# Transposes one quad ahead, layer 3 in the other dot bank, subtractions from PSUM, a ring of 19 rows and one gathered selected field

**Profiler page.** The page is one execution under the profiler, slowest core; times in us unless marked ns, Lnnn a source line. Parts: engine busy times, 40 slices in busy tenths (PEclk is TensorE's granted clock), DMA queues, the critical chain, the costliest instruction groups (busy, mean ns, idle before and its releaser), DMA issues.

```text
span 567.2 us, 19509 instructions
## 1 busy us (share of the span) xinstructions
PE 516.1 (91%) x7304; PEld 493.7 (87%) x7304; DVE 375.0 (66%) x804; ACT 271.6 (48%) x405; POOL 403.0 (71%) x419
## 2 busy tenths in 40 slices
PE   0567998999999999999999999999999999899797
PEld 0456897999899998999989998999989999799786
DVE  1375976677666866757766776767767577566753
ACT  0444554544554363645544445544635355454652
POOL 6787877777777777767777677767777777767710
PEclk9998999999999999999999999999999999999999
DMA  8999343444434444434444444334444444344310
GB/s 174 267 240 283 88 130 110 116 123 125 124 108 121 135 117 121 119 105 125 126 114 115 117 113 128 112 107 125 117 122 115 115 125 124 103 109 109 112 31 1
DMA packets 37956, 70.49 MB, mean 124 GB/s; under 512 B 13815, under 2 KB 21134, under 8 KB 37862
## 3 DMA queue, kind: packets, MB, share of 16 engines
q0 software_dynamic: 19824, 54.16, 34.1%
q1 hardware_dynamic: 12250, 9.83, 7.4%
q10 hardware_dynamic: 5788, 5.25, 4.0%
HBM read 69.20 MB, written 0.01 MB: 122 GB/s over the span
## 4 chain that ended last, share of the span: by engine, by line
PE 86%; POOL 4%; issue 3%; ACT 2%; DMA 2%; DVE 1%; DVEq 0%
PE sel_ps L448 30%; PE gram_ps L388 21%; PE tr_ps L357 16%; PE gram_ps L410 9%; POOL rows L343 4%; PE gram_ps L420 4%; DMA rows<-in_tbl,ids_sb 2%; PE gram_ps L428 1%; PE gram_ps L399 1%; ACT emb_t L568 1%; PE sel_ps L388 1%; PE tr_ps L410 1%; PE tr_ps L388 1%; DVE emb_t L568 0%; ACT dots L583 0%
## 5 line engine op out<-in xcount | busy, mean ns | idle before, releaser
L343 POOL DMA_INDIRECT rows<-in_tbl,ids_sb x413 | 402.3, 974 | 137.6 <-issue 124.1
L448 PE MATMUL sel_ps<-onehot,sel_high 125*128 125x256 f32 x736 | 186.9, 293 | 5.0 <-issue 2.4
L448 PE MATMUL sel_ps<-onehot,sel_low 125*128 125x256 f32 x736 | 180.1, 283 | 0.0
L568 ACT COPY emb_t<-tr_ps 128x512 f32<-128x512 f32 (+1 forms) x112 | 121.5, 1089 | 100.7 <-PE tr_ps L357 93.0
L448 PEld LDWEIGHTS sel_ps<-onehot,sel_high 125*128 125x128 f32 x736 | 141.1, 192 | 11.0 <-issue 8.4
L568 DVE COPY emb_t<-tr_ps 128x512 f32<-128x512 f32 (+1 forms) x112 | 118.9, 1063 | 36.6 <-PE tr_ps L357 35.6
L448 PEld LDWEIGHTS sel_ps<-onehot,sel_low 125*128 125x128 f32 x736 | 141.6, 192 | 0.0
L357 PE MATMUL tr_ps<-ident,rows 128*128 128x128 f32 x826 | 114.9, 281 | 27.3 <-DMA rows<-in_tbl,ids_sb 27.3
L388 PEld LDWEIGHTS gram_ps<-emb_t 128*64 128x64 f32 x3840 | 115.7, 138 | 15.0 <-issue 13.6
L388 PE MATMUL gram_ps<-emb_t 128*64 128x62 f32 x3840 | 120.8, 223 | 7.8 <-ACT emb_t L568 4.3
L662 DVE TENSOR_SCALAR onehot<-sel_ids,row_numbers 125x256 fp32r<-125x256 int32 x336 | 100.5, 367 | 35.3 <-PE sel_ps L448 34.0
(11 more groups left out here) (50 smaller groups left out, 172.5 us busy)
## 6 DMA issues: line engine op xcount, KB each, us to landing
fetched<-in_tbl SPq DMA_DIRECT2D x896, 1.0 KB
rows<-in_tbl,ids_sb POOLq DMA_INDIRECT x413
sel_raw<-in_tbl SPq DMA_DIRECT2D x6, 896.0 KB
sel_ids<-in_ids_by_field ACTq DMA_DIRECT2D x40, 128.0 KB
w_sb<-in_W_top SPq DMA_DIRECT2D x1, 1024.0 KB, 23.3
sel_raw<-in_tbl SPq DMA_DIRECT2D x6, 104.0 KB
dots_t<-in_ids_by_field SPq DMA_DIRECT2D x4, 128.0 KB, 12.8
w_sb<-in_W_top SPq DMA_DIRECT2D x1, 512.0 KB, 24.1
```

The lines of the kernel that those rows point to most:

```text
L343: pool.indirect_dma_start(out=rows[:, slot, :], out_offset=None, in_=tables[f], in_offset=bass.IndirectOffsetOnAxis(ap=ids_sb[:, t, f:f + ...
L448: last = nc.tensor.matmul(sel_ps[j % 2][:, h, :], table[:, i, c, h * P:(h + 1) * P], onehot[:, c, :], start=(c == 0 and table is sel_high) ...
L568: copy(emb_t[t % PAIR][:, h, :, first:first + count].rearrange("p (g s) f -> p f s g", s=QUAD), tr_ps[h][g % 2][:, 0:count, :].rearrange(" ...
```

**Starting point.**

| what | before |
|---|---|
| median of 3 runs | 569.84 us (564.45 to 569.88) |
| profiled execution, its span | 568.89 us, 567.2 us |
| TensorE busy (share of the span) | 516.1 us (91%) |
| GpSimd busy | 403.0 us (71%) |
| VectorE, ScalarE busy | 375.0 us (66%), 271.6 us (48%) |
| TensorE's waits for gathered rows | 27.3 us, 5 waits, all in the first 110 us |
| GpSimd's waits for a free ring row | 11.0 us, 14 waits |
| last gather begins | 540.3 us |

**Task.**

```python
e = jnp.stack([tbl_f[ids[:, f]] for f in range(32)], axis=1)   # 2048 x 32 x 256
dots = jnp.einsum('bnd,bmd->bnm', e, e)
z = dots[:, iu, ju]                                            # i < j: 496 of them
h = jnp.concatenate([z, dense_ctx], axis=1)                    # 512
h = jnp.maximum(h @ W_top1 + b_top1, 0.0)                      # 512
h = jnp.maximum(h @ W_top2 + b_top2, 0.0)                      # 256
y = h @ W_top3                                                 # 1
```

**Change tried.** The lines that matter, the rest left out:

```diff
-RING = 13
+RING = 19
-GATHERED = (2, 0, 0, 0, 0, 0, 0, 0)
+GATHERED = (2, 0, 0, 1, 0, 0, 0, 0)
+SPLIT_PIECES = 4
...
-    quad_sems = RING // QUAD + 1
+    quad_sems = RING // QUAD + 3
...
     def quad_turned(t, at):
-        g = t * quads + at + (t % PAIR if t > 1 else 0)
+        g = t * quads + at + (t > 1)
         return g if g < len(every_quad) else None
...
+    piece_cols = SELECT_CHUNKS * width // SPLIT_PIECES
+    two_bank_tables = n_sel - 2
+    def split_bank(at, piece):
+        return piece % 2 if at < two_bank_tables else 1
+    def pieces_before(at, piece):
+        q = at * SPLIT_PIECES + piece
+        return q - 1 if at < two_bank_tables else q
...
+        def y_ps(t):
+            return mlp_ps(t, 1)[0:1, P:2 * P]
...
@@ gram
+                if t == 0 and fill < 2:
+                    pe.wait_ge(pieces_split, (n_sel if fill else two_bank_tables) * SPLIT_PIECES)
...
                 elif k == 0:
+                    wait(pe, hid2_copied[0], t)
+                else:
                     wait(pe, y_copied, t)
-                else:
-                    wait(pe, hid2_copied[1], t)
...
@@ layer3 (and y_copy, which reads it)
-                    last = nc.tensor.matmul(mlp_ps(t, 0)[0:1, 0:P], w3_sb[:, i:i + 1], hid2_of(t)[:, i, :],
+                    last = nc.tensor.matmul(y_ps(t), w3_sb[:, i:i + 1], hid2_of(t)[:, i, :],
...
@@ odd_period on TensorE (the copies of VectorE and ScalarE likewise)
                 layer2(t - 1)
-                transpose(quad_turned(t, 5), 0)
+                turning(5)
                 layer3(t - 1)
-                transpose(quad_turned(t, 5), 1)
+                turning(6)
                 if t == 1:
-                    turning(6)
+                    turning(7)
...
@@ even_period on TensorE (the copies likewise)
                 turning(6)
                 select(late[3], 1)
-                turning(7)
...
@@ split_table on VectorE
-                dve.wait_ge(tables_high, at + 1)
-                nc.vector.tensor_tensor(sel_low[:, n].rearrange("p c w -> p (c w)"), sel_raw[:, n, :],
-                                        sel_high[:, n].rearrange("p c w -> p (c w)").bitcast(f32), ALU.subtract
-                                        ).then_inc(tables_split, 1)
+                low = sel_low[:, n].rearrange("p c w -> p (c w)")
+                for piece in range(SPLIT_PIECES):
+                    own = slice(piece * piece_cols, (piece + 1) * piece_cols)
+                    dve.wait_ge(piece_high, at * SPLIT_PIECES + piece + 1)
+                    nc.vector.tensor_tensor(low[:, own], sel_raw[:, n, own],
+                                            gram_ps[split_bank(at, piece)][0:select_rows, 0:piece_cols], ALU.subtract
+                                            ).then_inc(pieces_split, 1)
...
@@ even_period on VectorE: the first copy of a selected job between the dots' copies
-                dots_copy(dve, 0, copy, t - 1, 1)
-                for job in jobs(t - 1):
+                dve.wait_ge(gram_done[0], t * fills_each)
+                for s in range(QUAD - 1):
+                    dots_block(copy, t - 1, 2, s)
+                for job in jobs(t - 1)[:1]:
                     dve.wait_ge(gram_done[1], t * fills_each)
+                    sel_copy(copy, job, 1)
+                dots_block(copy, t - 1, 2, QUAD - 1).then_inc(dots_copied[0], 1)
+                for job in jobs(t - 1)[1:]:
                     sel_copy(copy, job, 1)
...
@@ high_table on ScalarE
-                copy(sel_high[:, n].rearrange("p c w -> p (c w)"), sel_raw[:, n, :]).then_inc(tables_high, 1)
+                high = sel_high[:, n].rearrange("p c w -> p (c w)")
+                copy(high, sel_raw[:, n, :]).then_inc(tables_high, 1)
+                act.wait_ge(tables_high, at + 1)
+                for piece in range(SPLIT_PIECES):
+                    own = slice(piece * piece_cols, (piece + 1) * piece_cols)
+                    wait(act, pieces_split, pieces_before(at, piece))
+                    copy(gram_ps[split_bank(at, piece)][0:select_rows, 0:piece_cols],
+                         high[:, own].bitcast(f32)).then_inc(piece_high, 1)
...
-    nc = bacc.Bacc("TRN2", target_bir_lowering=False, num_devices=1, dynamic_dma_scratch_size=8192)
+    nc = bacc.Bacc("TRN2", target_bir_lowering=False, num_devices=1, dynamic_dma_scratch_size=4096)
```

More of the change, by code:

```diff
@@ L136, in quad_turned, with fetched_field @@
     def quad_turned(t, at):
-        g = t * quads + at + (t % PAIR if t > 1 else 0)
+        g = t * quads + at + (t > 1)
         return g if g < len(every_quad) else None
     last_tile = tiles - 1
-    fetched_field = order[n_rows - 1]
-    assert all(t > 1 and not GATHERED[t // PAIR] for t in FETCHED) and n_rows % QUAD > 1
+    assert all(t > 1 for t in FETCHED) and n_rows % QUAD > 1
+    def fetched_field(t):
+        return order[n_gathered(t) - 1]
+    piece_cols = SELECT_CHUNKS * width // SPLIT_PIECES
[5 more added lines that the diff above has]
+        return q - 1 if at < two_bank_tables else q
     all_jobs = [(p, i) for p in range(tiles // PAIR) for i in range(GATHERED[p], n_sel)]
@@ L194, in build @@
         fetched = sbuf("fetched", [P, 2, width])
-        fetch_ids = sbuf("fetch_ids", [1, len(FETCHED), P], i32)
         ctx_sb = sbuf("ctx_sb", [P, tiles, ctx_width])
@@ L212, in ids_of @@
             return first_ids[:, i - GATHERED[0], :] if p == 0 else sel_ids[job_number(p, i) % 2][:]
+        onehot_at = -(-nc.sbuf_base // 32) * 32
         onehot = sbuf("onehot", [select_rows, SELECT_CHUNKS, pair_cols], f32r)
+        fetch_ids = nc.alloc_sbuf_tensor_at("fetch_ids", [P, len(FETCHED), P], i32, offset=onehot_at
+                                            )[select_rows:select_rows + 1]
+        assert len(FETCHED) * P <= SELECT_CHUNKS * pair_cols and select_rows < P
         row_numbers = sbuf("row_numbers", [select_rows, SELECT_CHUNKS])
@@ L238, in build @@
         tables_high = sem("tables_high")
-        tables_split = sem("tables_split")
+        piece_high = sem("piece_high")
+        pieces_split = sem("pieces_split")
         first_ids_loaded = [sem(f"first_ids_loaded{j}") for j in range(len(jobs(0)))]
@@ L306, in _ @@
             for n, t in enumerate(FETCHED):
-                sp.dma_start(fetch_ids[:, n, :], ids_by_field[fetched_field:fetched_field + 1, t * P:(t + 1) * P]
-                             ).then_inc(fetch_ids_loaded, DMA)
+                sp.dma_start(fetch_ids[:, n, :], ids_by_field[fetched_field(t):fetched_field(t) + 1,
+                                                                 t * P:(t + 1) * P]).then_inc(fetch_ids_loaded, DMA)
             sp.wait_ge(fetch_ids_loaded, len(FETCHED) * DMA)
-            table, most = tables[fetched_field], tables[fetched_field].shape[0] - 1
             for n, t in enumerate(FETCHED):
+                table = tables[fetched_field(t)]
                 if n >= 2:
@@ L316, in _ @@
                         fetch_ids[:, n, first:first + IDS_AT_ONCE], engines=[mybir.EngineType.SP], min_val=0,
-                        max_val=most, skip_runtime_bounds_check_because="ids are rows of their table")
+                        max_val=table.shape[0] - 1, skip_runtime_bounds_check_because="ids are rows of their table")
                     for at, row in enumerate(own):
@@ L439, in select @@
                     if i < GATHERED[0] or p == 0:
-                        pe.wait_ge(tables_split, table_place(i) + 1)
+                        pe.wait_ge(tables_high, table_place(i) + 1)
+                        pe.wait_ge(pieces_split, (table_place(i) + 1) * SPLIT_PIECES)
                     for u in range(PAIR):
@@ L672, in y_copy @@
                 dve.wait_ge(layer3_done, t + 1)
-                copy(y_of(t), mlp_ps(t, 0)[0:1, 0:P]).then_inc(y_copied, 1)
+                copy(y_of(t), y_ps(t)).then_inc(y_copied, 1)
             def turn_dots(t):
@@ L703, in odd_period @@
                 y_copy(t - 1)
+                emb(6)
                 if t == 1:
-                    emb(6)
+                    emb(7)
             def even_period(t):
@@ L740, in even_period @@
                 build_onehot(after[3], 1)
-                emb(7)
             def last_periods():
```

**Predicted.** From about 60 us TensorE is almost never idle and sets the time, with GpSimd's gathers beside it. Savings of 3.4 and 8.7 us less 2.5 us at the start make 9.6 us off 569.84: 560.2 us, range 554 to 567.

**Outcome.** About level: a run takes 0.47% less time than it did.

| | before | after |
|---|---|---|
| median | 568.17 us (20 runs) | 565.5 us (20 runs, 561.6 to 568.7) |
| ratio, 95% interval | | 0.9953 (0.9935 to 0.9971) |
| profiled execution's span | 567.2 us | 565.4 us |
| TensorE's waits for gathered rows | 27.3 us | 20.4 us |
| GpSimd's waits for a free ring row | 11.0 us | 6.4 us |

The account below looks back on a forecast made before the run.

Parts of the forecast that it names:

- about 1.24 us in each of seven odd periods, 8.7 us: End of odd periods: TensorE's waits for the second hidden copy and last quad's copy get covered by transposes, saving 8.7 us.
- The job: On TensorE, one selection job of 46 goes, 3.84 us, less some 0.4 us for four transposes: 3.4 us saved.
- The start: Subtractions reading PSUM stop holding gathers up, GpSimd gaining almost 10 us; against longer splits, the start ends about 2.5 us later.
- the longer split: In the start, ScalarE adds four copies per table; the last two tables use one bank, some 5 us a table.
- The strongest way to no gain: Single-bank splits delay first dot fills 7 us and more; gathers with half the descriptor scratch lose their lead: about 569 us.

**Why the prediction was wrong.**

The forecast was 560.2 us, 9.6 us less than the 569.84 us known then; measured were 2.7 us less (565.5 against 568.17 us, ratio 0.9953, 0.9935 to 0.9971). The direction and the range held, the size did not.

**Main cause: turning the quads one ahead brought nothing net, because what it saved at the end of the odd periods was lost at the end of the even ones.** The step that failed was "about 1.24 us in each of seven odd periods, 8.7 us". It had two waits of the odd period, for a copy before layer 3 and for the last quad's copy before the dots, covered by transposes. They did vanish from the chain, but for 0.11 us. But the quad that went into the odd period had stood at the end of the even one, behind the last selection, and had covered ScalarE's copies of that selection. Without it TensorE waits 0.83 to 0.87 us for them before the next dots (periods 2, 4, 8, 10, 12 and 14). The order also puts the short quad (0.44 us for four transposes) where a whole one (0.88 us) had covered VectorE's one-hot matrix for the last selection; that costs 0.4 to 0.6 us more (in period 4 the last two selections take 8.36 us, against 8.00 us before and 7.76 us in the run with the old order of transposes). So some 1.2 to 1.5 us are given back for the 1.24 us gained. Two runs show it. With the old order of transposes and all else of the change kept the kernel took 563.97 us (ratio 0.9938), no slower than the change. With only the last quad put back behind the last selection, a pair of periods fell from 65.8 to 64.9 us. What the change earned came with the selection job that it removes: with that job put back nothing was left of the gain (568.99 us, ratio 1.0004). The forecast read what ends the waits in the odd period, and never asked what the moved transposes covered where they were.

**A second limit stood close behind.** With that quad put back the kernel took 562.51 us (ratio 0.9900), less gain than the pairs promised: TensorE then waited 6.23 us at the last tile for a row that SyncE fetches sample by sample, at 0.527 us each, 67.4 us for a tile against 64.9 us for a pair of periods. In the changed kernel the last of these fetches starts at 533.0 us and is used at 542.3 us, so some 8 us more of gain were to be had before this limit; a gain of 9.6 us, 7.8 more than the 1.8 us between the two profiled spans, would have come right up to it. With the last tile's row gathered by GpSimd too, the kernel took 559.67 us (ratio 0.9825).

**The job: right, its size a little low.** For one selection job less, 3.4 us were forecast; the pair of periods that lost it fell from 65.78 to 61.61 us, 4.2 us. With the job put back alone the kernel took 568.99 us (ratio 1.0004).

**A part that the forecast left out.** VectorE now copies the first selected job ahead of the last block of dots, and the first selection of the even period starts without a wait. With the old order put back a pair takes 66.4 us instead of 65.8, and the kernel took 567.84 us (ratio 0.9974, 0.9942 to 1.0005); at the same granted clock, 0.994, it took 567.0 us against the changed kernel's 563.1. So with transposes one ahead and all the rest of the change the pairs are 0.6 us longer than before, and this reordering, which the forecast does not name, brought them back to 65.8.

**The start: the mechanism right, the balance too pessimistic.** That the subtractions read PSUM was to end the waits of the gathers, and the longer split was to cost 2.5 us net. That gathers beside a subtraction fall from 2.87 to 0.95 us is seen (GpSimd is busy 394.8 us instead of 403.0, with two gathers more), and that the single-bank tables take 4.6 us for their pieces. But in the six kernels that split from PSUM (the changed one and five variants of it) the first layer of tile 0 begins between 77.89 and 79.94 us, against 78.69 us before (from TensorE's timeline): from 0.8 us sooner to 1.25 us later. And the subtraction from PSUM spares a wait later: with it put back to SBUF TensorE waits 3.27 us for rows once more, until 89.40 us, and the kernel took 567.1 us (ratio 0.9987); how much of that time is this wait is not shown. The Trainium skill, in "SBUF — State Buffer", section "Who interferes with whom", says that a VectorE instruction with two inputs in SBUF contends with a GpSimd instruction that reads SBUF, and that one with at most one such input, outside the two-port modes, does not. The trace agrees: 2.87 us for a gather beside the first form, 0.95 us beside the second.

**The strongest way to no gain did not come.** It had the gathers lose their lead with half the descriptor scratch. The second fill of the first tile began 1.2 us later than before, and not 7 us and more. The last gather begins at 525.6 us, 14.7 us earlier than before, TensorE waits for gathered rows only in the first 60 us, and no gap between two gathers that was not a wait for another engine or for a transfer is longer than 0.32 us.

What stays open: the pairs with the old order of transposes are not all shorter than with the new one, as the pair that lost the job takes 63.1 us there and 61.6 us in the changed kernel; why the job is worth less there was not followed up. In the profiled run of the changed kernel the granted clock was 0.59 from 535 to 537 us, where the kernel before had 1.00 at the same step of the program, behind an equal wait of 4.4 us, and the first layer of tile 14 took 4.55 us instead of 3.57. Single profiles don't tell whether the change has a part in that.

**What to carry to other kernels.**

Before work is moved to fill a wait, look at what it filled where it was: list what lies behind it on its engine, and which copy of another engine ends meanwhile. Add up both ends of a period, not only the one with the wait. And when a forecast gives several microseconds, ask of each engine beside the path at what pace it could go at all: a side stream that takes longer per round than the main one, here 67.4 us for a tile's rows against 65.8 us for a pair of periods, only has the lead that it began with.

**What was not expected of the hardware.**

- SyncE needs on average 0.527 us for a one-row transfer whose address comes from a register, with the loading of the ids (eight at a time, some 0.8 us) in it; the issue itself is 0.225 us. 896 of these fill 471 us.
- VectorE's subtraction with one input in PSUM takes 0.69 us for 512 columns, 2.63 us for four in a row, against 2.29 us for 2048 columns from SBUF, so it is slower itself, and the kernel gains only by what GpSimd no longer waits.
